# Routing in three parts, and the shared expert of two batches behind the expert blocks

### Which function is being tuned?

```python
x = x + attention(layernorm(x), ctx, ctx)            # 16 heads, Wq for q, k and v
xn = layernorm(x)
scores = softmax(xn @ gate_w.T)                      # 8 experts
idx = top_k(scores + gate_b, 2); w = scores[idx]
h = silu((xn @ w1 + b1) * (xn @ w3 + b3))            # per expert, 352 hidden
y = sum over the 2 chosen of w * (h @ w2 + b2)
z = silu((xn @ sw1 + sb1) * (xn @ sw3 + sb3)) @ sw2 + sb2   # shared expert
out = x + y + z
```

### Which lines change?

- Routing has three parts: batches 0 and 1, batch 2, batch 3. Transposes, logits, choice, counts and slots of the first part run inside the last two head groups, and the scatter of those eight tiles is issued when their slots are done.
- The last group's scaling by the reciprocal sums moves from GpSimd to VectorE.
- Of the shared expert, batches 0 and 1 stay ahead of the blocks; batches 2 and 3 run behind them.
- The results of batches 2 and 3 are stored after both the gathered results and the shared expert were added; batch 3 is stored in two halves.

`choose`, `weights`, `slots`, `take_counts` and `shift_logits` take the number of a part in place of its bounds; that part of the diff is left out.

```diff
+    AHEAD_SH = B - 2
 ...
-            for b in range(B):
+            for b in range(B - 1):
                 sp.wait_ge(s_fin, b + 1)
+                if b >= AHEAD_SH:
+                    sp.wait_ge(s_y1, 1 + 2 * b + 2)
                 sp.dma_start(out_v[b], xres[:, TB * b:TB * b + TB, :]).then_inc(s_out, 16)
-            sp.wait_ge(s_out, 16 * B)
+            sp.wait_ge(s_fin, B)
+            for half in range(2):
+                sp.wait_ge(s_y1, 1 + 2 * (B - 1) + half + 1)
+                js = slice(2 * half, 2 * half + 2)
+                sp.dma_start(out_v[B - 1][:, js, :], xres[:, NT - TB + 2 * half:NT - TB + 2 * half + 2, :]).then_inc(s_out, 16)
+            sp.wait_ge(s_out, 16 * (B + 1))
 ...
+            for part, tiles in enumerate(ROUTE):
                 pool.wait_ge(s_slots, part + 1)
                 for j in range(*tiles):
                     for k in range(TOP_K):
 ...
-            def exps(i):
+            def exps(i, routed=None):
                 for t in range(TB):
+                    if t == 2 and routed is not None:
+                        exp_logits(routed)
                     if TB * i + t >= PROB_TILES:
                         act.wait_ge(s_pv, 2 + TB * i + t - PROB_TILES + 1)
                     for j in range(GH):
 ...
+            for i in range(NG * B - 1):
+                exps(i)
+            exps(NG * B - 1, 0)
+            exp_logits(1)
             sh_first(0, 0)
             sh_first(0, 1)
             sh_silu(0, 0)
+            x2T_evac(B - 1, 4)
+            sh_silu(0, 1)
+            exp_logits(2)
             sh_first(0, 2)
-            sh_silu(0, 1)
             sh_silu(0, 2)
-            sh_first(1, 0)
-            x2T_evac(B - 1, 4)
-            sh_first(1, 1)
-            sh_silu(1, 0)
-            exp_logits(1, NT - TB, NT)
-            sh_first(1, 2)
-            sh_silu(1, 1)
-            sh_silu(1, 2)
-            for b in range(2, B):
-                shared(b)
+            for ch in range(FC):
+                sh_first(1, ch)
+                sh_silu(1, ch)
             def x_evac(n, par):
                 act.wait_ge(s_xbp, n + 3)
 ...
                     h_make(n + 1, 1 - n % 2)
+            act.wait_ge(s_z, MAX_BLOCKS)
+            for b in range(AHEAD_SH, B):
+                for ch in range(FC):
+                    sh_first(b, ch)
+                    sh_silu(b, ch)
 ...
+            def outputs_scale(i, g):
+                dve.wait_ge(s_rsum, i + 1)
+                dve.tensor_tensor(tB[:, :, DK * (g % 2):DK * (g % 2) + DK], tA[:, :, 0:DK],
+                                  rsum[:, :].rearrange("p (a b) -> p a b", b=1).to_broadcast([P, S // 32, DK]),
+                                  ALU.mult).then_inc(s_scale, 1)
             def normalise(i, g):
 ...
                             max_first(1 - g % 2, rb + offs[g])
                             max_second(1 - g % 2, c0)
+                        if g == NG - 1:
+                            logits(0, 2, 2)
+                            dve.wait_ge(s_gl, 1)
+                            shift_logits(0)
                         normalise(i - 1, (g - 1) % NG)
 ...
                     if g == 2 and with_wo and not with_s1:
+                        x2T_copy(0)
+                        link(dve.memset(sh_hT[96:128, FC - 1, :], 1.0))
+                        link(dve.memset(bend[:, 0:1], 0.0))
+                        link(dve.tensor_copy(cum[:, 0, :], iota_r[:, :]))
                         dve.wait_ge(s_rc, rb + offs[2] + RING)
                         norm_stats(0, TB * (b - 1))
                         dve.wait_ge(s_ln, LN_X1 + N_LN * (b - 1) + TB)
                         norm_means()
                         norm_var(LN_X1 + N_LN * (b - 1) + 2 * TB)
-                        x2T_copy(0)
                         x2T_copy(1)
-                    if g == 3 and with_wo and not with_s1:
                         norm_rstd(LN_X1 + N_LN * (b - 1) + 2 * TB, 2 + b)
                         norm_apply(LN_X1 + N_LN * b, 0, TB * (b - 1))
+                    if g == 3 and with_wo and not with_s1:
+                        x2T_copy(2)
+                        dve.wait_ge(s_sw, 16 * 11)
+                        choose(0)
+                        weights(0)
+                        logits(2, 3, 3)
+                        dve.wait_ge(s_gl, 2)
+                        shift_logits(1)
+                        take_counts(0, 2)
+                        slots(0)
             def x2T_copy(b):
 ...
             loop(dve, 1, B - 1, steps)
             steps(B - 1)
-            c = [A1 + NG * B - 1]
-            x2T_copy(2)
-            logits(0, B - 1, 2)
-            dve.wait_ge(s_gl, 1)
-            shift_logits(0, NT - TB)
-            normalise(NG * B - 1, NG - 1)
-            link(dve.memset(sh_hT[96:128, FC - 1, :], 1.0))
-            link(dve.memset(bend[:, 0:1], 0.0))
-            link(dve.tensor_copy(cum[:, 0, :], iota_r[:, :]))
-            dve.wait_ge(s_sw, 16 * 11)
-            choose(0, 0, NT - TB)
-            weights(0, NT - TB)
-            sh_product(0, 0)
+            i = NG * B - 1
+            outputs_copy(i)
+            outputs_rsum(i)
+            outputs_scale(i, NG - 1)
+            outputs_back(i, NG - 1)
+            choose(1)
             for half in range(2):
                 tile = NT - TB + 2 * half
                 dve.wait_ge(s_lastp, half + 1)
             dve.wait_ge(s_ln, last + TB)
             norm_means()
             norm_var(last + 2 * TB)
-            sh_product(0, 1)
             norm_rstd(last + 2 * TB, 2 + B)
             norm_apply(last + N_LN, 0, NT - TB)
+            sh_product(0, 0)
+            weights(1)
+            take_counts(1, 7)
+            slots(1)
+            sh_product(0, 1)
+            logits(B - 1, B, 4)
+            dve.wait_ge(s_gl, 3)
+            shift_logits(2)
+            choose(2)
             sh_product(0, 2)
-            take_counts(0, 0, NT - TB)
-            slots(0, NT - TB)
+            weights(2)
+            take_counts(2, 5)
+            slots(2)
+            dve.tensor_copy(fill[:, :], cum[:, NT, :]).then_inc(s_fill, 1)
             sh_product(1, 0)
-            sh_add(0, 0)
-            sh_add(0, 1)
+            for half in range(2):
+                sh_add(0, half)
+            block_table()
             sh_product(1, 1)
-            logits(B - 1, B, 4)
-            dve.wait_ge(s_gl, 2)
-            shift_logits(NT - TB, NT)
-            choose(1, NT - TB, NT)
             sh_product(1, 2)
-            weights(NT - TB, NT)
-            take_counts(1, NT - TB, NT)
-            slots(NT - TB, NT)
-            dve.tensor_copy(fill[:, :], cum[:, NT, :]).then_inc(s_fill, 1)
-            sh_product(2, 0)
-            block_table()
-            for b in range(1, B):
-                for half in range(2):
-                    sh_add(b, half)
-                if b + 1 < B:
-                    for ch in range(1, FC):
-                        sh_product(b + 1, ch)
-                if b + 2 < B:
-                    sh_product(b + 2, 0)
+            for half in range(2):
+                sh_add(1, half)
             dve.wait_ge(s_up1, FC * SB)
             link(dve.memset(e_hT[96:128, :, FC - 1, :], 1.0))
-            dve.wait_ge(s_h1, FC * B)
+            dve.wait_ge(s_h1, FC * AHEAD_SH)
             A3 = c[0]
 ...
-            for b in range(B):
+            def results_sum(b):
                 js = slice(TB * b, TB * b + TB)
                 dve.wait_ge(s_g[b], 16 * TOP_K)
                 dve.tensor_tensor(xres[:, js, :], xres[:, js, :], gath[:, 0, js, :], ALU.add).then_inc(s_sum, 1)
                 dve.wait_ge(s_sum, b + 1)
                 dve.tensor_tensor(xres[:, js, :], xres[:, js, :], gath[:, 1, js, :], ALU.add).then_inc(s_fin, 1)
+            dve.wait_ge(s_h, 2 + MAX_BLOCKS)
+            sh_product(2, 0)
+            sh_product(2, 1)
+            results_sum(0)
+            sh_product(2, 2)
+            results_sum(1)
+            sh_product(3, 0)
+            results_sum(2)
+            dve.wait_ge(s_fin, 3)
+            for half in range(2):
+                sh_add(2, half)
+            results_sum(3)
+            sh_product(3, 1)
+            sh_product(3, 2)
+            dve.wait_ge(s_fin, 4)
+            for half in range(2):
+                sh_add(3, half)
 ...
+            def counts(part, bank):
+                lo, hi = ROUTE[part]
+                pe.wait_ge(s_sel, part + 1)
+                sel = selb[:, lo:hi, :].rearrange("p j e -> p (j e)")
+                n = (hi - lo) * E
+                pe.matmul(ps[:, bank, 0:n], tri[:, :], sel, start=True, stop=True)
+                pe.matmul(ps[:, bank, n:2 * n], ones_b[:, :], sel, start=True, stop=True).then_inc(s_cnt, 1)
+            ROUTER_AT = {(2, 0): [(router_transpose, 0, 0)],
+                         (2, 2): [(router_product, 0, 2), (router_transpose, 1, 0)],
+                         (2, 3): [(router_product, 1, 2)],
+                         (3, 0): [(router_transpose, 2, 0)],
```

(145 more changed lines are left out.)

### What does the profiler show before the change?

One profiled execution on the slowest core, in us unless ns is written; L12 is line 12 of the kernel. 1 busy time (PEld: TensorE's weight loads), 2 busy tenths in 40 slices (PEclk: granted clock), 3 DMA queues, 4 the chain that ended last, 5 costly groups with the idle time before them and its releaser, 6 DMA issues. The chain is left out here.

```text
span 546.6 us, 8992 instructions
## 1 busy us (share of the span) xinstructions
PE 493.0 (90%) x2297; PEld 260.7 (48%) x2298; DVE 378.5 (69%) x950; ACT 242.0 (44%) x504; POOL 132.1 (24%) x153
## 2 busy tenths in 40 slices
PE   3999589999999999999999999899999999999920
PEld 2545223223322332233445655467777777777710
DVE  6956599999899989986539583256556655565516
ACT  2575457776567666766433322223332333232300
POOL 5465222421010101100000577202222222222210
PEclk9999889999999999999889999999999999999975
DMA  8889632343232322200029985212222122221139
GB/s 263 193 247 208 225 101 68 86 102 86 69 69 70 68 69 69 70 2 1 1 68 361 320 278 162 68 41 58 59 72 63 58 58 68 67 58 58 58 128 352
DMA packets 45935, 61.80 MB, mean 113 GB/s; under 512 B 9354, under 2 KB 39027, under 8 KB 45907
## 3 DMA queue, kind: packets, MB, share of 16 engines
q1 hardware_dynamic: 42498, 52.09, 34.8%
q0 software_dynamic: 3408, 9.38, 4.5%
HBM read 41.56 MB, written 19.76 MB: 112 GB/s over the span
## 5 line engine op out<-in xcount | busy, mean ns | idle before, releaser
L950 DVE TENSOR_REDUCE nmax<-ps 128x1 f32<-128x512 f32 x256 | 161.5, 673 | 16.6 <-PE ps L1396 16.0
L758 ACT ACTIVATE arena<-ps 128x512 f32<-128x512 f32 x256 | 134.2, 601 | 75.1 <-PE ps L1496 74.6
L1614 PE MATMUL ps<-arena,work 128*128 x312 | 105.2, 460 | 0.0
L1396 PE MATMUL ps<-arena 112*128 112x512 bf16 x256 | 97.1, 388 | 3.9 <-DVE nmax L950 3.8
L1496 PE MATMUL ps<-arena 114*128 114x512 bf16 x256 | 97.1, 389 | 2.0 <-ACT arena L758 1.9
L673 POOL DMA_INDIRECT results<-work,token x39 | 37.2, 955 | 142.1 <-DVE work L1297 142.1
L1420 PE MATMUL ps<-arena 128*32 128x512 f32 x512 | 69.9, 619 | 1.0 <-ACT arena L758 1.0
L1614 PEld LDWEIGHTS ps<-arena,work 128*128 128x128 f32 x312 | 54.7, 190 | 20.8 <-issue 2.5
L1496 PEld LDWEIGHTS ps<-arena 114*128 114x128 bf16 x256 | 24.8, 99 | 77.3 <-ACT arena L758 42.5
L1631 PE MATMUL ps<-arena,work 128*128 (+1 forms) x234 | 57.0, 379 | 0.7 <-ACT work L831 0.7
L824 ACT ACTIVATE work<-work 128x352 f32<-128x352 f32 x39 | 19.4, 497 | 73.6 <-DVE work L1280 73.6
(11 more groups left out here) (157 smaller groups left out, 558.1 us busy)
## 6 DMA issues: line engine op xcount, KB each, us to landing
arena<-q_parts SPq DMA_DIRECT2D x32, 192.0 KB, 3.8
arena<-k_parts SPq DMA_DIRECT2D x32, 192.0 KB, 4.1
arena<-in_L_ffn_w SPq DMA_DIRECT2D x16, 352.0 KB
work<-slot_rows SPq DMA_DIRECT2D x39, 130.0 KB, 2.3
arena<-results SPq DMA_DIRECT2D x8, 512.0 KB, 6.9
arena<-in_L_ffn_b SPq DMA_DIRECT2D x2, 1408.0 KB
xres<-in_x SPq DMA_DIRECT2D x4, 512.0 KB, 7.5
work<-in_ctx SPq DMA_DIRECT2D x4, 512.0 KB, 6.6
```

The lines of the kernel that those rows point to most:

```text
L758: act.activation(probs[:, GH * ((TB * i + t) % PROB_TILES) + j, :], ps[:, s2_bank(i, n), :], ACT.Exp, scale=SCALE).then_inc(s_exp, 1)
L950: dve.tensor_reduce(nmax[:, par, u:u + 1], ps[:, BR + bank, :], AX_X, ALU.max, negate=True).then_inc(s_rc, 1)
L1396: pe.matmul(ps[:, BR + bank, :], q_st[0:SR, slot_, j, P * c:P * c + P], k_st[0:SR, slot_, j, :], start=True, stop=True).then_inc(s_rp, 1)
L1614: ins = pe.matmul(ps[:, 1 + 2 * par + half, 0:F], xbT[:, par, k, :], w13_sb[:, ex, k, F * half:F * half + F], start=(k == 0), stop=(k == K ...
```

### How long did it take before?

| what | value |
|---|---|
| median of 3 runs | 546.25 us (545.44 to 547.08) |
| the profiled execution: time, and its span | 548.32 us, 546.6 us |
| TensorE (PE) busy | 493.0 us, 90% |
| VectorE (DVE) busy | 378.5 us, 69% |
| ScalarE (ACT) busy | 242.0 us, 44% |
| GpSimd (POOL) busy | 132.1 us, 24% |
| mean granted TensorE clock, share of full | 0.969 |
| moved by DMA | 61.80 MB |

### What happened to the run time?

Run time went up by 1.1%.

| | before | after |
|---|---|---|
| median | 546.39 us (4 runs) | 552.11 us (4 runs) |
| the profiled execution: time, and its span | 548.32 us, 546.6 us | 552.42 us, 550.7 us |
| PE busy | 493.0 us | 496.9 us |
| PE's first shared-expert matmul | 282.7 us | 281.2 us |
| first transpose of the first block | 350.7 us | 338.8 us |

The ratio of after to before is 1.0107, 95% interval 1.0089 to 1.0124: slower by some 5.8 us, where 545.3 us was forecast, with a chance of 0.42 for a gain. The front gave 10.1 us (524.0 - 513.9) and the stretch behind the blocks took 14.2 us (36.8 - 22.6), so the span grew by 4.1 us. Of the front's 10.1 us, 1.5 us come from an earlier first shared-expert matmul.

A forecast was written before the change was run, and what follows sets the result against it. TensorE was taken to bound the kernel where the change acts, with data setting the front's gain. Front gain 17 us less 1.5 put the last expert matmul at 508.5; plus 37.8 gave 546.3, less one microsecond 545.3 us, range 541.8 to 549.2.

The forecast's parts named there:

- The 15.8 us for a batch: TensorE's time for one batch of the shared expert: 10.46 us up and 5.36 us down.
- data and not TensorE would set the first block: Ahead of the first block, TensorE finishes by about 320 us, POOL's scatter by about 325 us; TensorE then idles for rows.
- so 330 us; rows follow at about 333.5 us: Ahead of the blocks: 17 MB at some 365 GB/s take 46 us from 284 us; then the first block's rows come.
- the term for the front: Between attention and blocks: the first block's rows, awaited until 350.7 us before, come at about 333.5 us, a 17 us gain.
- The clock: At the first block: after 12 us idle, TensorE's first matmuls run slow, costing an estimated 1.5 us of the front's gain.
- The last expert matmul: End of the expert blocks: with a net front gain of 15.5 us, it ends at 508.5 us.
- The tail: Behind the blocks: shared expert of two batches, ScalarE and VectorE passing the last product, add and store, 37.8 us in all.
- one further microsecond: Taken off the whole sum, since weights may land before the padding and the clock may hold.
- The way to slower that was named: In front: early scatter and routing waits cut the gain to 12 us, giving 549 us; chance of slower 0.28.
- Its first half: Ahead of the blocks: early scatter writes delay the expert weights; no size of its own was given.
- Its second half: In the last head group: routing adds waits; no size of its own was given.

### Why was the prediction wrong?

The main cause: two batches of the shared expert, 31.8 us of TensorE, were moved behind the expert blocks, but only the first of them bought anything in front. With none behind, the blocks' first expert matmul stood 80.7 us after the first matmul of the shared expert; with one behind 65.1 us; with two, the change as made, 64.9 us. The first batch bought 15.5 us, the second 0.3 us, because TensorE then idled 16.1 us for the first block's rows. (With two behind, the first transpose came 1.7 us sooner than with one, but the down product after the idle time ran 1.3 us longer, at the lower clock.) Behind the blocks the tail was 22.3 us with none, 23.5 us with one, 36.8 us with two: the first fitted over the gather and the stores for 1.2 us, the second cost 13.3 us. With the second batch put back alone, the kernel took 540.84 us, 0.9857 of before; as made it takes 552.11 us, 1.0107. The ratios lie 0.025 apart, some 13.7 us, and the rows give 13.0 us (13.3 - 0.3).

The new routing is the other part of the sum. Alone, with all of the shared expert ahead of the blocks, the kernel took 557.24 us, 1.0158 of before, and the front was 7.0 us longer: TensorE waited 2.69 us for VectorE, which was still busy with slots when the last head group ended, 1.57 us ahead of the last transposes and 2.47 us for the last part's choice. Seen from before: +7.0 for the routing, -15.5 and -0.3 for the two batches in front, +14.2 in the tail, gives +5.4 us; the timed ratio is +5.8 us. The sum holds in this order of steps only: in the kernel as made the routing's waits are hidden in the idle 16 us. And the 7.0 us are not a loss that could simply be dropped. In the kernel before, TensorE had waited 2.36 us for the first rows as it was, 68.0 us after the first shared matmul; as made, the first transpose came at 57.6 us, and with the first scatter held back at 65.2 us, so the early scatter is most of what brings the rows forward. No run has the old routing with a batch moved behind the blocks, so what a cheaper routing would give with one behind stays open.

Point by point:

- The 15.8 us for a batch, and that data and not TensorE would set the first block: right. TensorE was done at 322.7 us where about 320 was said, and GpSimd's scatter at 324.5 us where 325 was.
- The step that failed: "so 330 us; rows follow at about 333.5 us", the term for the front, 17 us. The first transpose came at 338.8 us, 11.9 us ahead of 350.7. The 17 MB of weights, scatter and padding were put down at a steady 365 GB/s, the better slices of the view before, and the padding's issue at nothing. The engines moved 16.0 MB from 281 to 329 us at a mean of 334 GB/s, and at that rate the last megabyte would have landed at about 332 us (an estimate). But the padding stores, issued one expert after another behind the weights, at about 1.67 us each, went on to 334.96 us, and the rows were asked for at 336.46. With these stores moved to ScalarE's queue and issued by 325.2 us, the first transpose came only 2.4 us earlier, because the engines were then full until past 332 us. Two limits lay close together. Without the 2.8 MB of bias loads it came 8.1 us earlier; that took bytes away and freed the padding's place in the queue at once.
- The clock: 1.5 us was said. The down product behind the wait took 6.79 us in place of 5.36, and the transpose 0.66 in place of 0.41: 1.7 us. Right.
- The last expert matmul: 508.5 us was said, 513.9 us measured; 5.3 of the 5.4 us are the front's miss.
- The tail: 37.8 us was summed, 36.8 us measured. Right, and this was the warning that was not heeded: 15 us more behind the blocks need 15 us from the front, and the front's term had no margin. The forecast's own sum ended at 546.3 us; one further microsecond was taken off in case the weights landed before the padding and the clock held. The clock did not hold (0.50 while TensorE waited), and the weights' issue was indeed over by 313.6 us, ahead of the padding, but the first rows wait for the padding too, so that bought nothing.
- The sum was of the span (546.3 us against 546.6) and the forecast of the median, which lay 0.35 us below that span. That slip is too small to matter.
- The way to slower that was named, early scatter writes that delay the weights and waits from the routing, so that the front gives only 12 us and the time is 549 us: the result was of that kind and worse, 10.1 us and 552.1. Its first half is shown: with the first scatter held back the last padding store went out 8.6 us sooner after the first shared matmul. But the early scatter was no net loss, since without it the first transpose came 7.7 us later. Its second half is not what happened: the routing's waits were there and lay hidden in front of the idle 16 us.

Not settled: why the block loop took 2.2 us more in the profile of the kernel with none behind.

### What carries over to other kernels?

When work is moved out of a stretch into idle time elsewhere, take it in pieces, and count each piece twice: what it frees in front, up to the moment at which the next wait takes over, and what it adds behind, beyond the idle time there. Here one batch of 15.8 us was almost all gain and the second almost all loss; the best of the three splits was the one that brought TensorE to the first block about a microsecond after its rows came. When that next wait is for data, look for everything that must land, the small stores that are issued last among it, and take the rate from the whole stretch and not from its best slices.

### What did the runs show that I had not expected?

- The stores of padding rows are 1.07 MB in 16 issues, and they took the queue 20 us (314.7 to 334.96 us): 6.11 us for the first, held behind the weights, and in the end 1.67 us for each expert, while the DMA share was down to 0.25 at the end.
- The same down product of the shared expert, 24 matmuls, took 5.36 us where TensorE had been busy before it. Behind an idle stretch, in which the granted clock had fallen to 0.50, it took 8.09 us after a wait of 6.7 us, 6.79 us after 16.1 us and 7.18 us after 24.2 us; so the loss did not grow with the wait.
- Early scatter writes hold weights back (the last padding store at 53.4 us with them, at 44.8 us without, counted from the first shared matmul) and are still worth 7.7 us, since GpSimd needs 40 us to issue its 32 scatters.
